# A strided exponent mask, the last tile's rounding on VectorE, and 24 unread products on TensorE

## The edit

The exponent mask in `magic` reads and writes its 128x512 tile in another order of elements: the innermost step is 32 elements instead of 1. For the last tile, the subtraction of `chosen` and the whole quantisation after the block maxima go from GpSimd to VectorE, which works in the halves of `H` instead of `VB` and `MB`; there the mask keeps the plain order. The residual sum of tile 13 (`fed(LAST - 2)`) is issued one round earlier, ahead of that work and behind the last block scales. TensorE makes 24 products of 128x128 with 128x512 bfloat16 into bank 0 in the last three rounds, 4, 12 and 8 of them; no instruction reads them. Before them it waits until all sums of the first residual are made.

```diff
@@ -21,6 +21,8 @@
 EPS = 1e-5
 ROWS = NB * L
 PAIRS = ROWS // P
+LAST = PAIRS - 1
+DRAIN_BUSY = ((0, 4), (6, 6), (5, 3))
 HC = ROWS // 2
 SEQ = HC // L
 N = 512
@@ -504,6 +506,11 @@
                         last = mm(bank(1), xqT[:, c * P:(c + 1) * P], wqT[:, c * V:(c + 1) * V],
                                   start=False, stop=(c == VC - 1))
                     last.then_inc(s_f, 1)
+
+            def kept_busy(k):
+
+                for j in range(k):
+                    mm(bank(0), ident_bf[:, :], wqT[:, j % VC * V:(j % VC + 1) * V], start=True, stop=True)
 
             def mixed(m):
 
@@ -579,6 +586,10 @@
                 weight_rest_forms(t - 7)
                 weight_forms(t - 7)
                 feed_forward(t - 10)
+                if t == LAST + 7:
+                    pe.wait_ge(s_sum[0], PAIRS)
+                if LAST + 7 <= t < LAST + 10:
+                    kept_busy(DRAIN_BUSY[t - LAST - 7][0])
                 correlation(t - 5)
                 if t == 5:
                     transposes(0, VC, bank(4))
@@ -588,6 +599,8 @@
                     pe.wait_ge(s_sq1, SLOTS + 2)
                     mm(bank(4), mat(MEAN), SQ_LAST, start=True, stop=True).then_inc(s_var1, 1)
                 quantized_to_channels(t - 9)
+                if LAST + 7 <= t < LAST + 10:
+                    kept_busy(DRAIN_BUSY[t - LAST - 7][1])
                 out_rest(t - 7)
                 projection(t)
                 if t == 2:
@@ -879,7 +892,7 @@
 
             def chosen(n):
 
-                if here(n):
+                if here(n) and n < LAST:
                     pool.wait_ge(s_mr, n + 1)
                     if n >= 1:
                         pool.wait_ge(s_wt, n)
@@ -1052,7 +1065,8 @@
 
             def magic(which, count):
                 dve.wait_ge(s_scaled[which], count)
-                do(ts(MB.bitcast(I32), VB.bitcast(I32), 0x7F800000, None, ALU.bitwise_and))
+                do(ts(MB.bitcast(I32).rearrange("p (b k) -> p k b", k=BLK), VB.bitcast(I32).rearrange("p (b k) -> p k b", k=BLK),
+                      0x7F800000, None, ALU.bitwise_and))
                 ts(MB, MB, 0.25, MAGIC, ALU.max, ALU.mult).then_inc(s_magic[which], 1)
 
             def seqs(ap):
@@ -1161,8 +1175,32 @@
 
             def rounding(n):
 
-                if here(n):
+                if here(n) and n < LAST:
                     magic(1, n + 1)
+
+            def last_chosen(n):
+
+                if n == LAST:
+                    dve.wait_ge(s_mr, n + 1)
+                    dve.wait_ge(s_wt, n)
+                    tt(WN, G, REST, ALU.subtract).then_inc(s_wn, 1)
+
+            def last_quantized(n):
+
+                if n == LAST:
+                    vb, mb = H[:, 0:N], H[:, N:2 * N]
+                    top, inverse = (qs[:, (2 * (n % 2) + k) * NBLK:(2 * (n % 2) + k + 1) * NBLK] for k in range(2))
+                    dve.wait_ge(s_amax[1], n + 1)
+                    do(tt(inverse.bitcast(I32), ends[:, :], top.bitcast(I32), ALU.subtract))
+                    do(tt(blocks(vb), blocks(row(n)), inverse.unsqueeze(2).broadcast_to([P, NBLK, BLK]), ALU.mult))
+                    do(ts(mb.bitcast(I32), vb.bitcast(I32), 0x7F800000, None, ALU.bitwise_and))
+                    ch(ts(mb, mb, 0.25, MAGIC, ALU.max, ALU.mult))
+                    do(ts(vb, vb, 1.5, -1.5, ALU.min, ALU.max))
+                    do(tt(vb, vb, mb, ALU.add))
+                    do(tt(vb, vb, mb, ALU.subtract))
+                    dve.wait_ge(s_qt[1], n)
+                    tt(blocks(xq[:, :]), blocks(vb), top.unsqueeze(2).broadcast_to([P, NBLK, BLK]), ALU.mult
+                       ).then_inc(s_qd[1], 1)
 
             def last_norm(s, rs):
 
@@ -1221,11 +1259,16 @@
             for m in range(SLOTS + 1):
                 slot(m)
             for t in range(PAIRS + 11):
-                fed(t - 10)
+                if t != LAST + 8:
+                    fed(t - 10)
                 attended(t)
                 weight_products(t - 6)
                 block_scales(t - 7)
+                if t == LAST + 7:
+                    fed(LAST - 2)
+                last_quantized(t - 7)
                 without_largest(t - 5)
+                last_chosen(t - 5)
                 largest(t - 4)
                 if t == 6:
                     last_norm(1, RS_LAST)
```

## The program it belongs to

```python
x = layernorm(x + attn(x))            # 512 -> 64 channels, 4 layers of a scan over time and a small MLP, 64 -> 512
x = layernorm(x + xattn(x, ctx, ctx)) # autocorrelation by FFT over time; top 8 lags per channel, softmax, weighted sum of shifted values
x = layernorm(x + ffn(x))             # both operands in MXFP4, then a 512x512 product

def quantize_mxfp4(t):                # blocks of 32 values share a power of two
    shared_exp = floor(log2(amax)) - 2
    v = tb / exp2(shared_exp)
    e = clip(floor(log2(maximum(abs(v), 2.0 ** -10))), 0, 2)
    step = exp2(e - 1)
    q = clip(round(abs(v) / step) * step, 0, 6) * sign(v)
    return q * exp2(shared_exp)
```

## Baseline

| what | value |
|---|---|
| median time, 3 runs | 324.37 us |
| profiled execution, its own time | 324.38 us |
| its span | 322.2 us |
| busy: TensorE, VectorE, ScalarE, GpSimd | 269.6, 266.8, 239.5, 184.4 us |
| TensorE's granted clock, whole span | 0.964 |
| period of one tile on GpSimd, about 209 us into the span | 9.86 us |
| VectorE's last `match_replace` of the last tile | 288.00 us, 0.21 us long |
| VectorE's block scales of the last tile | 304.91 to 305.81 us |
| four matmuls of `feed_forward`, tile 13 and tile 15 | 1.04 us at 303.28 us, 1.89 us at 314.85 us |
| last product of the last tile ends, TensorE | 316.74 us |
| last residual sum, VectorE | starts 316.78 us |

### Its profile

How to read it: one execution, slowest core, us unless ns; L and a number is a source line. 1 busy time by engine, 2 the same in 40 slices (tenths; PEclk the granted TensorE clock), 3 DMA queues, 4 the chain that set the end, 5 groups by cost and what they waited for, 6 DMA issues and landing times.

```text
span 322.2 us, 4490 instructions
## 1 busy us (share of the span) xinstructions
PE 269.6 (84%) x1088; PEld 110.6 (34%) x1096; DVE 266.8 (83%) x864; ACT 239.5 (74%) x556; POOL 184.4 (57%) x233
## 2 busy tenths in 40 slices
PE   1597788988989887898999999999989899769443
PEld 1223222322323232254543555534544434413110
DVE  5979989889889894458999999999999999876530
ACT  6056789889899798967767789888889785665524
POOL 1027422203204204023399989999999999997792
PEclk9999999999999999999999999999999999996955
DMA  6999999502114002500000000000000010000003
GB/s 208 395 263 341 344 164 219 141 2 63 39 29 132 31 0 40 92 2 1 2 0 1 2 0 2 33 35 35 3 33 34 33 35 34 1 33 35 33 34 130
DMA packets 14415, 24.56 MB, mean 76 GB/s; under 512 B 2611, under 2 KB 3251, under 8 KB 14390
## 3 DMA queue, kind: packets, MB, share of 16 engines
q1 hardware_dynamic: 12310, 20.09, 18.5%
q0 software_dynamic: 2080, 4.19, 7.6%
HBM read 15.89 MB, written 4.19 MB: 62 GB/s over the span
## 4 chain that ended last, share of the span: by engine, by line
POOL 35%; PE 21%; issue 13%; DVE 13%; ACT 13%; DMA 3%; SPq 1%; POOLq 0%; DVEq 0%; ACTq 0%
POOL big L893 5%; POOL big L886 5%; POOL big L899 5%; POOL xq L795 4%; POOL big L877 3%; POOL big L790 3%; POOL X L909 3%; DMA big<-in_xT_dram 3%; ACT L720 2%; PE ps L361 2%; POOL big L892 2%; PE ps L535 2%; PE ps L450 2%; PE ps L476 2%; PE ps L422 2%
## 5 line engine op out<-in xcount | busy, mean ns | idle before, releaser
L1074 DVE SCALAR_TENSOR_TENSOR X<-ps,X 128x512 f32<-128x512 f32 x48 | 31.2, 684 | 15.6 <-PE ps L504 6.6
L621 ACT ACTIVATE big<-X,lnv 128x512 f32<-128x512 f32 x48 | 34.3, 714 | 11.8 <-DVE X L1074 11.7
L372 PE MATMUL ps<-ctx_ring,consts 64*128 64x512 f32 (+1 forms) x96 | 34.9, 633 | 0.0
L422 PEld LDWEIGHTS ps<-consts,big 96*128 96x128 f32 x256 | 30.7, 192 | 6.6 <-DVE big L1109 2.7
L1151 DVE TENSOR_TENSOR big<-ps,ctxf 128x512 f32<-128x512 f32 x48 | 30.4, 681 | 1.9 <-PE ps L458 1.2
L422 PE MATMUL ps<-consts,big 96*128 96x64 f32 x256 | 30.9, 274 | 1.2 <-DVE big L1109 1.1
L649 ACT ACTIVATE X<-X,lnv 128x512 f32<-128x512 f32 x32 | 25.9, 809 | 0.6
L806 POOL TENSOR_TENSOR big<-big 128x512 f32<-128x512 f32 x4 | 5.8, 1443 | 35.4 <-DVE big L1187 25.2
L1139 DVE MATCH_REPLACE8 big<-w,big 128x64 f32<-128x64 f32 x128 | 25.1, 209 | 0.0
L886 POOL TENSOR_TENSOR big<-big 128x512 f32<-128x512 f32 x16 | 20.3, 1267 | 6.5 <-DVE big L1139 6.0
L790 POOL TENSOR_TENSOR big<-X,qs 128x512 f32<-128x512 f32 x20 | 20.9, 1048 | 1.6
(11 more groups left out here) (172 smaller groups left out, 664.5 us busy)
## 6 DMA issues: line engine op xcount, KB each, us to landing
big<-in_xT_dram SPq DMA_DIRECT2D x4, 1024.0 KB, 9.4
ctx_ring<-in_ctx_dram SPq DMA_DIRECT2D x16, 256.0 KB, 4.9
out_dram<-X SPq DMA_DIRECT2D x16, 256.0 KB, 2.0
X<-in_x_dram SPq DMA_DIRECT2D x2, 1536.0 KB, 11.6
X<-rows_sb POOLq DMA_DIRECT2D x1, 3072.0 KB, 21.6
X<-in_wq_dram SPq DMA_DIRECT2D x1, 1024.0 KB, 5.9
X<-in_x_dram SPq DMA_DIRECT2D x2, 512.0 KB, 4.1
X<-rows_sb POOLq DMA_DIRECT2D x1, 1024.0 KB, 8.7
```

The lines of the kernel that those rows point to most:

```text
L372: mm(bank(LANE_BANK[lane]), mat((CY_0, CY_1, CY_C)[f])[half, :], ctx_ring[half, r * N:(r + 1) * N], start=True, stop=True).then_inc(s_cfor ...
L422: last = mm(ps[:, 2 * N + j * P + b * L:2 * N + j * P + (b + 1) * L], PQ[0:EVEN, b * N + j * P:b * N + (j + 1) * P], mat(IC_E)[0:EVEN, 0:L ...
L621: squared[k, n] = chain(a(JUNK[k], row(n), ACT.Square, bias=st[:, 0:1], scale=-float(V), accum_out=st[:, 2:3]))
L1074: stt(row(m), bank(b), 0.0, row(m), ALU.add, ALU.add, accum_out=st[:, 0:1]).then_inc(s_sum[k], 1)
```

## Measured

The edit saved 0.83% of the run time.

The changed kernel takes 322.52 us (median of 12 executions), the kernel before on the same chip 324.72 us; the ratio is 0.9917, 95% interval 0.9895 to 0.9939. It is faster by about 0.83%, 2.7 us, where 4.6 us was forecast. One execution of the changed kernel took 911.86 us; it is left out of the ratio, and nothing measured here explains it.

What follows compares the result with a forecast made beforehand. GpSimd was taken to bound the steady part, 9.86 us per tile. Gains of 3.3 (last tile), 1.0 (clock) and 0.7 (mask) make 5.0, less 0.4 for products in the way: 4.6 us, so 319.8 us, range 317.8 to 321.8.

Steps and rivals of the forecast that it cites:

- The term for the mask: Steady part: strided mask on VectorE lets GpSimd win 0.2 us per tile, 0.5 to 1 us over 13 tiles; 0.7 summed.
- the term for the last subtraction: Drain: subtracting on VectorE in 0.68 us lets TensorE's transposes start 1.05 us earlier, passed on to the last scales.
- the step that the strided form would not wait: Steady part: VectorE's strided mask takes about 0.65 us without waiting for GpSimd; the wait mostly moves to the next operation.
- the case named for the other side: Drain: clock stays half, 20 unread products delay real ones, 9.4 us; about 328 us; chance of slower by over 0.3%: 0.04.
- The last tile's quantisation on VectorE: Drain: about 4.6 us on VectorE, ending near 310.1 instead of 313.44, 3.3 us earlier including the subtraction's 1.05.
- The unread products: Drain: if they hold TensorE's clock, the last product loses 1 us; less about 0.4 for products in the way.
- the drain: End of the kernel: 3.3 us from the last tile ending earlier, 1.0 from the clock, less 0.4 for products in the way.

## Review

### Why the prediction was wrong

The direction was right and the size too large: 322.52 us was measured where 319.8 us was forecast, outside the range of 317.8 to 321.8 us, and the gain was 2.7 us in place of 4.6 us. The term for the mask had the wrong sign, the term for the last subtraction was too small, and a later start of the steady part was not in the sum.

**The strided mask, forecast as a gain of 0.5 to 1 us: it costs 2.2 to 3.0 us. This is the main cause of the small gain.** The prediction said that the strided form would take about 0.65 us and would not wait for GpSimd, and that the wait would mostly move to the operation behind it. The duration was nearly right: alone it takes 0.61 to 0.62 us, the plain one 0.42. That it would not wait was wrong, and no wait moved: the multiplication behind it took 427 ns as before. In the steady part the mask took 1221 ns instead of 1024, so it kept the whole wait and added its own 0.20 us. GpSimd's next small operation took 674 ns instead of 475, and the period of a tile 10.06 us instead of 9.86; over the steady part that made 2.4 us (145.14 instead of 142.71 from GpSimd's first subtraction of weights to its scaling of tile 13), and two more kernels with the strided mask took as long there, 145.16 and 145.23. With the mask alone put back into plain order the changed kernel took 320.86 us, 1.50% below the kernel before instead of 0.83%. The strided mask alone in the kernel before gave 328.25 us, 0.93% above it. Making the plain mask twice lengthened the period by 0.44 us, so the extra length is what costs, and no stride is needed for it.

The prediction gave no row for the step that the strided form would not wait. The trace of before has no strided mask and could not show it, and neither the range nor the case named for the other side had a price for a strided mask that still waits. Why it takes 0.20 us longer alone than the plain one, no run here shows. The Trainium skill, in "SBUF — State Buffer", section "Who interferes with whom", says that a `tensor_scalar` of VectorE can enter the modes that use two ports, that it then contends with GpSimd, and that whichever of the two comes second is blocked for the other's whole operation. The trace agrees: a mask begun 0.18 us into a GpSimd operation ended 0.48 us after it and took 1.56 us. The Trainium skill, in "VectorE: DVE Perf Modes", section "Mode 2×_2P — use both read ports for one tensor", has the tensor split at its outermost dimension, which the strided order leaves even (32 by 16). By that rule a stride alone does not take the operation out of the mode, and the trace agrees with that too: the wait stayed, and 0.62 us is still under the 0.69 us of VectorE's two-operand operations of this size.

**The last subtraction on VectorE, forecast 1.05 us: 1.9 us (0.59%, interval 0.27 to 0.91%).** With it alone moved, the kernel took 323.31 us. The start of TensorE's transposes came 1.39 us earlier. The prediction counted only the wait, 1.05 us, and not that TensorE was at half clock there. The clock fell with the subtraction moved too, but came back sooner: a pair of the last tile's products took 2.08 us in the kernel before and 1.34 us with the subtraction moved, and the four behind it 1.27 and 1.13.

**The last tile's quantisation on VectorE, forecast 2.25 us (3.3 less the 1.05 of the subtraction): 2.6 us.** With it moved, the sum of tile 13 ahead of it, and the subtraction, the mask and the products as before, the kernel took 322.58 us. In the changed kernel it took 4.79 us where 4.6 was forecast: with a GpSimd operation beside it, one of the seven large operations took 0.89 us instead of 0.43.

**The unread products, forecast 0.6 us net (1.0 less 0.4): not resolved.** Without them the kernel took 323.35 us, 0.5 us more by the ratios, with overlapping intervals. Their mechanism is in the traces. The last four matmuls run at 2.4 GHz (granted clock 1.00) and take 1.04 us with them, and at 1.2 GHz (0.50) 1.89 us without. The first four also stand ahead of a product that was ready, and VectorE then waits 0.41 us for TensorE before the last tile's sum; this is about the 0.4 us that was taken off.

**The start of the steady part, not in the sum.** In the profile of the changed kernel it comes 2.41 us later: 0.64 us behind a transfer in the first stage, the rest behind a fall of TensorE's granted clock, to 0.50 from 32 to 36 us and 0.68 from 36 to 40, which the kernel before does not show. Eight of eleven executions had the lower mean clock that this fall gives (0.983 to 0.986) and took 321.65 to 323.40 us; three, with 0.996, took 320.79 to 321.23, which lies within the forecast range. Nothing ties the fall to the change: of the six variants profiled besides it, two fell there, one with the strided mask and one with the plain one, and four did not. How often the kernel before falls there is open. If it never does, this is an estimated 1.4 us of the missing 1.9 (eight of eleven times the 1.9 us between the two groups); if it does as often, it is nothing. The mask's 2.4 us lie in the steady part, behind it and apart from it.

In all: 3.9 us was forecast for the drain. Everything but the mask measured 4.9 us (the 1.50% of the kernel with the plain mask), 1.0 more. The mask missed by about 3 us (0.7 forecast as gain, 2.2 measured as loss). The two misses together are the 1.9 us between forecast and result; how far the early clock fall is contained in the 2.2 us is not separated. The feared case, products that delay everything at half clock, did not come: the clock was 1.00 from 300 to 315 us. It was also summed too low: with its 9.4 us for twenty delaying products at 0.47 us each, 324.37 - 3.3 - 0.7 + 9.4 is 329.8 us and not 328.

### What to carry to other kernels

When an operation looks slow because it waits for another engine, first ask whether the new form still waits; if it does, its own extra length comes on top, and where neither engine has slack every tile pays it: 0.2 us of mask became 0.2 us per tile and 2 to 3 us in all. A form that is slower alone should be tried alone, since here good moves in the drain (4.9 us) hid a bad one in the steady part. In a drain, moving the last tile's steps from a slow engine to an idle fast one is worth the difference of their durations, and more where it also ends a wait of TensorE sooner.

### What the runs showed of the hardware that was not expected

A strided float32-sized mask over 128x512 runs 0.61 to 0.62 us alone, between the plain mask's 0.42 and the 0.69 of operations with two operands, and meets GpSimd just as the plain one does: beside a GpSimd operation it took up to 1.57 us, the plain one up to 1.47.

The reverse also shows. VectorE's moved subtraction, with both operands in SBUF, ran from 292.87 to 293.56 us in the changed kernel, and GpSimd's scaling beside it took 1.41 us in place of 1.05. GpSimd's timeline there:

```profile
293.07 1.41 POOL L803 TENSOR_TENSOR big<-X,qs 128x512 f32<-128x512 f32 x1
```

Whether TensorE's clock falls behind the same products and nearly the same wait differs. After a wait of 2.25 us with the subtraction alone moved, of 2.24 us with the mask of the changed kernel made plain, and of 2.22 us in the kernel before and with the quantisation alone moved, the last tile's products ran partly at half clock. After 2.42 us in the changed kernel and 2.44 us with its unread products left out they ran at full clock, though the wait was longer. The rows are of the changed kernel:

```profile
292.84 0.38 PE L486 MATMUL ps<-ident_bf,xq 128*128 128x128 bf16 x4 [2.42 <-POOL xq L808]
293.06 1.08 PE L471 MATMUL ps<-big,consts 128*128 128x512 f32 x2
294.00 0.63 PE L440 MATMUL ps<-consts,big 128*128 128x128 f32 x4
294.56 1.08 PE L478 MATMUL ps<-big,consts 128*64 128x512 f32 x4
```

The two at full clock have the strided mask and the moved subtraction together; a kernel with either alone fell. Each is one profile, so whether the pair causes this or chance did stays open. If the pair does, it would explain why the mask costs less inside the change, 2.2 us, than alone, 3.0; the intervals of the two overlap.
